# One query matrix for the dense layer, and attention dots taken from the accumulator banks, in a four-layer graph kernel

## The chip, the cores and the metric

The kernel runs on all 8 cores of one Trainium2 chip. The batch of 16 graphs is split, two graphs to a core, and every core holds all weights; no core talks to another. The metric is the device time of the slowest core in microseconds (us).

## What is computed

Each graph has 512 nodes with 256 features, `x`, and an adjacency matrix of 512 x 512. Four graph layers follow one another, each on the rectified layer norm of the running `x`, and each adds its result to `x`. Cut to what matters here:

```python
h = relu(layernorm(x));  x = x + L0(h)     # attention with 8 heads of 32, masked softmax, relu, Wo
h = relu(layernorm(x));  x = x + L1(h)     # three layers, see below
h = relu(layernorm(x));  x = x + L2(h)     # dense attention with a full score matrix, elu
h = relu(layernorm(x));  x = x + L3(h)     # rank-one attention, elu

# L1, for l in 0, 1, 2
si, sj = x @ attn_w[l, :d], x @ attn_w[l, d:]           # the attention dots
attn = softmax(mask(leaky(si[:, None] + sj[None, :] + attn_b[l])))
h = layernorm(x + attn @ x) * g1[l] + beta1[l]
x = layernorm(h + gelu(h @ W1[l] + b1[l]) @ W2[l] + b2[l]) * g2[l] + beta2[l]

# L2
h = x @ W.T + b
scores = (h @ attn) @ h.T                               # masked, softmax over the last axis
out = elu(softmax(scores) @ h)
```

## The kernel before

A core holds its two graphs as two streams, 0 and 1 (A and B in the prediction). Each stream's rows lie in four tiles of 128 nodes. Products that need more than fp16 are formed as three fp16 products of upper and lower halves (`mm3`, L404 to L408: upper x upper, upper x lower, lower x upper), so most tensors exist as a `_hi` and a `_lo` part, and each such split takes a ScalarE copy and a VectorE subtraction. The eight PSUM banks are two each of `U`, `Y`, `P` and `G`.

Every engine runs its own program and they meet in semaphores. The order of the work within an engine is written out by hand. First come the heads of layer L0, for both streams: a loop over steps `i` from -24 to 73. At step `i` from 0 to 63 TensorE forms the transposed scores of one head and column tile (L769, L771), ScalarE takes their exponential (L1168), and every fourth step a block is weighed with the values (L833). Row products (L756) run 24 tiles ahead of the scores, four tiles at each fourth step, and VectorE reduces each to its row maxima (L1401). `turn_top` (L794) sends the maxima of a group of 16 tiles to ScalarE and by a DMA into the key stacks, where the first score of that group waits for them. At step 30 VectorE copies stream 0's mask (`copy_mask`, L509), into the place where GpSimd splits the weights `W1[0]` and `W1[1]` (`split`, L657), and it waits until both are split. Weights come in twice, as fp32 by SyncE's queue and cast to fp16 by GpSimd's; the step at which a cast is issued stands in `CAST_AT`, that of a split in `SPLIT_START`.

From step 40 on a planner's result takes over: `ORDER`, a string of digits. Each stream's work after L0 is cut into 181 pieces by `yield` in a generator for each engine, and a digit says whose piece is next: stream 0, stream 1 or the heads (2). All engines follow the same string. Within an engine the pieces run strictly in that order, so a piece that waits holds up the other stream's pieces behind it.

The pieces that matter here:

- `forward` (one layer of L1's feed-forward): eight chunks of up product into a `U` bank (TensorE), gelu (ScalarE, L1282), subtraction for the lower half (VectorE, L1590), down product into the two `Y` banks, which are first seeded by a transpose (`seed`, L1008). Behind the last down product VectorE takes statistics from the `Y` banks (L1605), moments, and after a `yield` the centrings (L1610, which free the `Y` banks), the eight dots of the next layer (`dots`, L1455) on the centred rows, and the scaling by the inverse deviation (L1618), for which `row_scores` (L921, TensorE) waits.
- `rank1` and `tail`: row scores, masked maxima (L1513), Prelu and Exp, transposes of the probabilities (L959), their split (L1262, L1538), the weighing (`mm3` into `G`) and the sums (L1548).
- `dense` (L2): twelve products for `h` into `U`; ScalarE adds the bias twice, into `tT` in fp32 and `hT_hi` (L1294); VectorE forms `hT_lo` (L1642); TensorE turns `tT` back (L1058) into `G`, for the values; twelve products for `h @ attn`; ScalarE and VectorE split them (L1306, L1649); then 24 products for the scores and a masked maximum (L1653).
- `elu_tiles`: per tile VectorE scales (L1667), takes the minimum with zero (L1670), ScalarE the exponential (L1271), VectorE joins them (L1677) and adds to `x` (L1680).

## Time and profile before

| what | value |
|---|---|
| time before, median of 3 runs | 491.34 us (490.65 to 491.88) |
| the profiled execution, its time | 491.78 us |
| its span, from first to last instruction, on the slowest core | 490.0 us |
| spans of the eight cores | 481.2 to 490.0 us |
| mean granted clock of TensorE on the slowest core | 0.928 |
| TensorE busy with products | 390.5 us, 80% |
| VectorE busy | 318.4 us, 65% |
| ScalarE busy | 252.0 us, 51% |
| GpSimd busy | 81.6 us, 17% |

All rows below are of core 5, the slowest, unless they say otherwise. PE is TensorE, PEld its weight loads, DVE is VectorE, ACT ScalarE, POOL GpSimd, SP SyncE. A row of the timeline gives start, duration, engine, line, operation, written tile <- read tiles, shapes and count; what stands in square brackets is how long the engine sat idle before it and who ended that. The granted clock is a share of full speed: 1.00 is 2.4 GHz and 0.50 is 1.2 GHz, so a mean between them is a mixture of the two.

### The profile page before, as it was taken

Reading aid. Unit: us, or ns where it says so; the run is one execution under the profiler, and the core shown is the slowest. Engines: PE = TensorE matmul, PEld = TensorE weight load, DVE = VectorE, ACT = ScalarE, POOL = GpSimd, SP = SyncE. Lnnn points to the kernel's source line nnn. Section 1 sums busy time; section 2 is a strip of 40 time slices with the busy share of each in tenths; the row PEclk is TensorE's granted clock in tenths of the full one; section 3 lists DMA queues with packets and bytes.
Section 4 is the critical chain, followed back from the end, with each engine's and each line's share of the span. In section 5 each row is a group of like instructions: output and inputs, shape, how many; then the busy total and the mean of one; then the engine's idle time right before and its main releaser. Section 6 shows DMA issues by size and latency. Waiting matters only on the chain.

```text
span 490.0 us, 7461 instructions; the slowest of 8 cores (481.2 to 490.0 us)
## 1 busy us (share of the span) xinstructions
PE 390.5 (80%) x2626; PEld 241.8 (49%) x2626; DVE 318.4 (65%) x937; ACT 252.0 (51%) x454; POOL 81.6 (17%) x95
## 2 busy tenths in 40 slices
PE   5868877858988569989569988868998977788674
PEld 5432232214326347746457645656764644547464
DVE  5985733435524964594698577498447496859677
ACT  2433435424765274546666464738363537454682
POOL 3220700160020043401024101020000010000000
PEclk9976999959999779999989999959999989999799
DMA  7469798802000034030003000000000000000001
GB/s 220 124 147 224 146 106 180 253 3 86 2 0 2 0 45 128 1 88 0 1 1 45 1 0 2 0 1 0 2 2 0 1 0 2 0 1 1 1 11 76
DMA packets 22788, 23.33 MB, mean 48 GB/s; under 512 B 7120, under 2 KB 18656, under 8 KB 22496
## 3 DMA queue, kind: packets, MB, share of 16 engines
q1 hardware_dynamic: 18144, 19.44, 14.7%
q0 software_dynamic: 4480, 3.41, 5.6%
q8 instruction: 21, 0.34, 0.3%
q14 instruction: 15, 0.12, 0.1%
q10 hardware_dynamic: 128, 0.02, 0.0%
HBM read 23.09 MB, written 3.15 MB: 54 GB/s over the span
## 4 chain that ended last, share of the span: by engine, by line
PE 44%; DVE 22%; issue 15%; ACT 11%; DMA 5%; POOL 2%; SPq 0%; ACTq 0%; POOLq 0%; DVEq 0%
PE U L406 5%; PE U L408 4%; PE U L407 4%; PE Y L833 3%; DMA weights_hi<-in_L_gnn_W 3%; PE Y L406 3%; PE Y L408 3%; PE Y L407 3%; PE G L406 3%; PE G L408 3%; PE G L407 3%; DVE arena L1538 2%; DVE arena L1610 2%; ACT probs L1252 2%; DVE probs L1455 2%
## 5 line engine op out<-in xcount | busy, mean ns | idle before, releaser
L1590 DVE TENSOR_TENSOR arena<-U,arena 128x512 f16<-128x512 f32 x48 | 33.2, 691 | 59.3 <-ACT U L1282 59.0
L1282 ACT ACTIVATE arena<-U,b_col 128x512 f16<-128x512 f32 x48 | 33.0, 687 | 63.9 <-PE Y L408 56.6
L1168 ACT ACTIVATE arena<-U 128x512 f32<-128x512 f32 x64 | 36.3, 596 | 52.3 <-PE U L771 51.0
L394 POOL TENSOR_TENSOR rstd<-ve,minus_half 128x4 f32<-128x4 f32 x20 | 20.2, 1012 | 250.7 <-DVE mean_neg L523 250.7
L406 PE MATMUL Y<-weights_hi,arena 128*128 128x256 f16 x192 | 52.3, 272 | 2.9 <-DVE arena L1590 2.0
L406 PE MATMUL U<-hT_hi,weights_hi 128*128 128x512 f16 x120 | 46.4, 386 | 8.5 <-DVE arena L1590 5.1
L408 PE MATMUL Y<-weights_hi,arena 128*128 128x256 f16 x192 | 52.3, 273 | 0.0
L407 PE MATMUL Y<-weights_lo,arena 128*128 128x256 f16 x192 | 52.3, 272 | 0.0
L406 PE MATMUL G<-arena 128*128 128x256 f16 x160 | 45.4, 284 | 1.6 <-DVE arena L1548 1.5
L407 PE MATMUL U<-hT_lo,weights_hi 128*128 128x512 f16 x120 | 46.0, 383 | 0.0
L408 PE MATMUL U<-hT_hi,weights_lo 128*128 128x512 f16 x120 | 45.8, 382 | 0.0
L407 PE MATMUL G<-arena 128*128 128x256 f16 x160 | 45.4, 284 | 0.0
L408 PE MATMUL G<-arena 128*128 128x256 f16 x160 | 45.3, 283 | 0.0
L959 PE MATMUL P<-ident,probs 128*128 128x128 f32 x160 | 25.3, 291 | 21.0 <-DVE arena L1538 19.1
L1538 DVE TENSOR_TENSOR arena<-P,arena 128x512 f16<-128x512 f32 x40 | 27.2, 683 | 17.0 <-ACT arena L1262 17.0
L959 PEld LDWEIGHTS P<-ident,probs 128*128 128x128 f32 x160 | 19.1, 149 | 26.3 <-issue 22.0
L1282 ACT ACTIVATE U<-U,b_col 128x512 f32<-128x512 f32 x48 | 31.3, 652 | 0.0
L1262 ACT ACTIVATE arena<-P 128x512 f16<-128x512 f32 x40 | 22.7, 587 | 13.2 <-PE P L959 13.0
L771 PE MATMUL U<-probs,ident_bf 128*128 128x512 bf16 x64 | 25.3, 396 | 0.0
L406 PEld LDWEIGHTS U<-hT_hi,weights_hi 128*128 128x128 f16 x120 | 11.9, 99 | 24.2 <-issue 8.2
L406 PEld LDWEIGHTS Y<-weights_hi,arena 128*128 128x128 f16 x192 | 18.8, 98 | 9.0 <-ACT U L1282 2.8
L1252 ACT ACTIVATE probs<-probs,less_top 128x512 f32<-128x512 f32 x32 | 22.6, 710 | 0.0
(253 smaller groups left out, 898.7 us busy)
## 6 DMA issues: line engine op xcount, KB each, us to landing
arena<-in_L_gnn_W SPq DMA_DIRECT2D x4, 1024.0 KB, 6.6
weights_hi<-in_L_gnn_W POOLq DMA_DIRECT2D x6, 512.0 KB, 8.4
qk_parts<-arena SPq DMA_DIRECT2D x8, 256.0 KB, 9.6
mask_self<-in_L_gnn_W SPq DMA_DIRECT2D x2, 1024.0 KB, 10.3
arena<-qk_parts SPq DMA_DIRECT2D x12, 128.0 KB, 2.8
x<-in_x SPq DMA_DIRECT2D x2, 512.0 KB, 8.0
z<-in_adj SPq DMA_DIRECT2D x1, 1024.0 KB, 10.2
probs<-in_adj SPq DMA_DIRECT2D x1, 1024.0 KB, 7.4
```

The lines of the kernel that those rows point to most:

```text
L394: nc.gpsimd.tensor_tensor(rstd[:, s, :], ve[:, s, :], minus_half[:, :], ALU.pow)\
L406: nc.tensor.matmul(dst, ah, bh, start=start, stop=False, skip_group_check=True)
L407: nc.tensor.matmul(dst, ah, bl, start=False, stop=False, skip_group_check=True)
L408: return nc.tensor.matmul(dst, al, bh, start=False, stop=stop, skip_group_check=True)
L771: nc.tensor.matmul(bank[:, :], ident_bf[:, :], MASK_T[s][:, j, :], start=False, stop=True, skip_group_check=True).then_inc(sT_ps, 1)
L959: last = nc.tensor.transpose(PB[t % 2][:, j * P:j * P + P], PR[:, s, t, j * P:j * P + P], ident[:, :])
L1168: nc.scalar.activation(PT[:, i % (2 * HG), :], U[i % 2][:, :], ACT.Exp, scale=SCALE)\
L1252: nc.scalar.activation(PR[:, s, t, :], PR[:, s, t, :], ACT.Exp, bias=less_top[:, s, t:t + 1], accum_out=RSUM[:, s, 0, t:t + 1]).then_inc(p ...
L1262: nc.scalar.activation(PTH[:, t, :], PB[t % 2][:, :], ACT.Copy).then_inc(pt_hi[s], 1)
L1282: nc.scalar.activation(dst, U[c % 2][:, :], ACT.Gelu, bias=b1_col[:, l, c:c + 1]).then_inc(g_ready[s], 1)
L1538: v.tensor_tensor(PTL[:, i, :], PB[i % 2][:, :], PTH[:, i, :], ALU.subtract)\
L1590: v.tensor_tensor(GL[:, c % 2, :], U[c % 2][:, :], GH[:, c % 2, :], ALU.subtract)\
```

## The change

Five things change.

1. **The query matrix is formed once.** Since the softmax does not see a term that is the same along a row, the scores of L2 can be formed from `xr`, the rectified norm, by one matrix `W.T attn W` and one vector. In the heads, at steps 38 and 39, TensorE forms that matrix in fp32 (`query_half_product`, `query_product`), times 16 to keep its lower half exact enough, and the vector `u_col` with it; ScalarE and VectorE split it into the weights' place. `dense` then needs one product of twelve parts for the query with `u_col` as bias, the values by one product in normal layout (`to_N`, 24 products of 256 columns), and the scores against `xr`. The bias `b` is added in ELU, since the weights of a softmax sum to one. The cast and split of `attn` go.
2. **Dots from the banks.** For layers two and three of L1 the dots are taken of the raw rows in the `Y` banks, with `g2` multiplied into the attention vectors beforehand, and then corrected by mean times a constant. Four stand between statistics and moments, four behind the moments, ahead of the `yield`; the corrections, the scaling and then the centrings behind it.
3. **Rows earlier in the heads.** From step 8 on a quad of row tiles every three steps, so that the last row tile falls to step 31 in place of 39; the maxima's transfers at -6, 9, 21, 33 in place of -6, 10, 26, 42.
4. **Loads and masks.** The load, cast and split of `W1[1]` move behind the rows; `copy_mask` of stream 0 stands at step 36 and waits only for the split of `W1[0]`; on SyncE's queue the return of stream 1's queries and keys and the load of `W2[0]` come ahead of the constants.
5. **ELU** takes `relu(-x)` and `exp` of its negative on ScalarE, and VectorE adds `max(x, 0)` to the sum directly, one VectorE instruction fewer a tile. GpSimd's power waits for the variance alone. `ORDER` is another.

The diff, cut to its core:

```diff
+QUADS_AT = (0, 4, 8, 11, 14, 17, 20, 23, 26, 29)
-TOP_AFTER = -6
+TOP_AT = (-6, 9, 21, 33)
+SPREAD_AFTER = (TAKE_AFTER + 4, TAKE_AFTER + 3, TAKE_AFTER + 4, TAKE_AFTER + 3)
-COPY_MASK_AT = (LAST_TILE - 34, LAST_TILE - 6)
+COPY_MASK_AT = (LAST_TILE - 28, LAST_TILE - 6)
+QUERY_AT = FIRST_WOVEN - 2
+QUERY_UNIT = 16.0
 ORDER = (
...
-dense_steps = steps("XU", "XG", "GUH", "PGUH", "PGH", "PG")
+dense_steps = steps("UH", "UGH", "PGH", "PGH", "PG", "")
-SPLIT_START = [(2, 2), (5, 4), (15, 4), (20, 4)]
+SPLIT_START = [(2, 1), (5, 4), (20, 4), (52, 4)]
...
 def copy_mask(s):
-    dve.wait_ge(w_lo, LO_DONE[W_UP + 1])
+    dve.wait_ge(w_lo, LO_DONE[W_UP])
...
 # SyncE, behind load_weight(W_UP, 0, W1[0], ...)
+sp.wait_ge(top_ready, 1)
+sp.dma_start(KS[1][K_STACK:K_STACK + 1, :, :], KS[0][K_STACK:K_STACK + 1, :, :]).then_inc(stack_in[0][1], 16)
+for m in range(2):
+    bounce_out(sp, 1, m)
+sp.wait_ge(bounced[1], 16 * 4)
+for m in range(2):
+    bring(1, m)
+sp.wait_ge(row_max, 2 * TILES)
+load_weight(W_DOWN, 0, W2[0], loaded["down"])
 load_const(a_bc[:, 0:L1N, :, :], bcast(attn_w.rearrange("l (a d) -> l a d", a=2)))
...
-sp.wait_ge(w_lo, LO_DONE[W_UP])
-load_weight(W_UP + 1, 0, W1[1], loaded["up"])
...
 sp.wait_ge(w_lo, LO_DONE[W_DOWN])
 sp.wait_ge(row_max, LAST_TILE)
+load_weight(W_UP + 1, 0, W1[1], loaded["up"])
+sp.wait_ge(w_lo, LO_DONE[W_UP + 1])
 load_weight(W_DOWN + 1, 0, W2[1], loaded["down"])
...
 # TensorE, at step QUERY_AT, and query_product (of QHALF, behind its copy) at the step after
+def query_half_product():
+    pe.wait_ge(loaded["tail"], 16 * 2)
+    pe.wait_ge(l2b_in, 16)
+    for i in range(ND):
+        free.wait(f"G{i}")
+    for m in range(ND):
+        for k in range(ND):
+            a = SLOT[W_TAIL][:, 2 * D + k * D + m * P:2 * D + k * D + m * P + P]
+            first, end = m == 0 and k == 0, k == ND - 1
+            nc.tensor.matmul(GB[0][:, m * D:m * D + D], a, SLOT[W_TAIL][:, k * D:k * D + D],
+                             start=first, stop=end, skip_group_check=True)
+            last = nc.tensor.matmul(GB[1][:, m:m + 1], a, l2b_col[:, k:k + 1], start=first, stop=end,
+                                    skip_group_check=True)
+    last.then_inc(query_ps, 1)
...
 # ScalarE, one and two steps later
+nc.scalar.activation(QHALF, GB[0][:, :], ACT.Copy).then_inc(query_half, 1)
+nc.scalar.activation(WH[:, W_TAIL, 512:1024], GB[0][:, :], ACT.Copy, scale=QUERY_UNIT).then_inc(query_hi, 1)
...
 # TensorE, dense
-pe.wait_ge(wT_lo, 1)
+pe.wait_ge(query_lo, 2)
 for m in range(ND):
     free.wait(f"U{m}")
-    to_T(U[m], s, W_TAIL, 0, m).then_inc(h2_ps[s], 1)
-    free.by(f"U{m}", (h2_f[s], 2 * (m + 1)))
-yield
-for t in range(NT):                              # the transposes of tT into G
...
+    to_T(U[m], s, W_TAIL, 1, m).then_inc(ha_ps[s], 1)
     free.by(f"U{m}", (ha_lo[s], m + 1))
+yield
+pe.wait_ge(wT_lo, 1)
+for i, last in enumerate(to_N(GB, "G", s, W_TAIL, 0)):
+    last.then_inc(hn_ps[s], 1)
+    free.by(f"G{i}", (xlo_ready[s], USE_L2 + 1))
 yield
 pe.wait_ge(ha_lo[s], ND)
 # the scores as before
...
 # VectorE, end of forward
 for t in range(NT):
     v.bn_stats(stats[:, s, t, :], summed(t)).then_inc(stat_done[s], 1)
+if l < L1N - 1:
+    dots(s, l + 1, sml[:, s, 1, :], 1, summed)
 moments(s, 3 + 2 * l)
+if l < L1N - 1:
+    dots(s, l + 1, sml[:, s, 0, :], 0, summed)
 yield
+if l < L1N - 1:
+    n = dots_of(l + 1)
+    dve.wait_ge(var_ready[s], 2 * (3 + 2 * l + 1))
+    for a in range(2):
+        dve.wait_ge(dot_done[s], n - 3)
+        v.scalar_tensor_tensor(sml[:, s, a, :], mean_neg[:, s, :], g2_dots[:, l, a:a + 1], sml[:, s, a, :],
+                               ALU.mult, ALU.add).then_inc(dot_done[s], 1)
+    dve.wait_ge(dot_done[s], n - 1)
+    dve.wait_ge(rstd_ready[s], 3 + 2 * l + 1)
+    v.tensor_tensor(sml[:, s, 0:2, :], sml[:, s, 0:2, :],
+                    rstd[:, s:s + 1, :].to_broadcast([P, 2, NT]), ALU.mult).then_inc(dot_done[s], 1)
 for t in range(NT):
     v.scalar_tensor_tensor(XN[s][:, t, :], summed(t), mv[:, s, t, 0:1], g2_bc[:, l, :],
                            ALU.subtract, ALU.mult).then_inc(y_ready[s], 1)
 dve.wait_ge(y_ready[s], NT * (3 + 2 * l + 1))
 if l < L1N - 1:
-    for a in (1, 0):
-        dots(s, l + 1, sml[:, s, a, :], a)
...
 # ELU: ScalarE
+nc.scalar.activation(RES[s][:, t, :], XN[s][:, t, :], ACT.Relu, scale=-1.0).then_inc(mn_ready[s], 1)
-nc.scalar.activation(RES[s][:, t, :], RES[s][:, t, :], ACT.Exp).then_inc(ex_ready[s], 1)
+nc.scalar.activation(RES[s][:, t, :], RES[s][:, t, :], ACT.Exp, scale=-1.0).then_inc(ex_ready[s], 1)
 # ELU: VectorE
-v.tensor_scalar(RES[s][:, t, :], XN[s][:, t, :], 0.0, None, ALU.min).then_inc(mn_ready[s], 1)
+v.scalar_tensor_tensor(X[s][:, t, :], XN[s][:, t, :], 0.0, X[s][:, t, :], ALU.max, ALU.add)
...
```

In the new `ORDER` the pieces around the hand-overs stand as follows. Stream 0's last pieces of its first `tail` come ahead of stream 1's entry into layer one. At the end of a `forward` of stream 0 in layers one and two the order is: its last down product, the first piece of stream 1's `forward`, its statistics piece, stream 1's first subtraction, its centring piece, stream 1's next pieces with the seed. In L2 stream 0's first dense piece stands ahead of the closing pieces of stream 1's third `forward`, and its second piece behind them.

## Rows read from the trace of the kernel before

**Rows 1.** The head of the page: span, and the spread of the cores.
```profile
span 490.0 us, 7461 instructions; the slowest of 8 cores (481.2 to 490.0 us)
```

**Rows 2.** Stretches: length, busy us (instructions) of each engine, granted clock, DMA share, GB/s.
```profile
core 5: us, PE busy (x) PEld busy (x) DVE busy (x) ACT busy (x) POOL busy (x), PEclk, DMA share, GB/s
96.00:108.00 12.00, 6.13 (x25) 1.18 (x26) 4.68 (x11) 1.54 (x3) 10.51 (x13) 0.61 0.12 40
160.00:177.00 17.00, 6.70 (x36) 5.00 (x35) 15.64 (x59) 7.90 (x16) 5.07 (x5) 0.71 0.00 0
177.00:396.00 219.00, 189.55 (x1325) 134.59 (x1325) 144.78 (x443) 121.37 (x204) 36.91 (x37) 0.96 0.09 18
```

**Rows 3.** Timeline of the heads: GpSimd's split, the mask copy, TensorE's two waits.
```profile
70.09 0.38 PE L769 MATMUL U<-arena 97*128 97x512 f16 x1 [3.13 <-issue]
95.97 4.49 POOL L657 TENSOR_TENSOR weights_lo<-mask_self,weights_hi 128x512 f16<-128x512 f32 x4 [35.41 <-DMA mask_self<-in_L_gnn_W]
100.49 1.63 DVE L509 COPY mask_self<-mask 128x2048 bf16<-128x2048 bf16 x1 [6.41 <-POOL weights_lo L657]
102.79 0.60 PE L756 MATMUL G<-arena 32*128 32x512 f16 x1 [4.57 <-DVE nmin L1401]
```

**Rows 4.** Timeline of SyncE's queue: stream 1's parts fetched, then `W1[1]`.
```profile
82.00 0.32 SPq L580 DMA_DIRECT2D weights_hi<-qk_parts  x1
...
87.56 0.43 SPq L571 DMA_DIRECT2D mask_self<-in_L_gnn_W  x1
```

**Rows 5.** fp32 passes in the chain, two groups of the page, TensorE at step 40.
```profile
12.30 1.56 PE G L861 x14
...
L1590 DVE TENSOR_TENSOR arena<-U,arena 128x512 f16<-128x512 f32 x48 | 33.2, 691 | 59.3 <-ACT U L1282 59.0
L1168 ACT ACTIVATE arena<-U 128x512 f32<-128x512 f32 x64 | 36.3, 596 | 52.3 <-PE U L771 51.0
...
116.37 0.39 PE L769 MATMUL U<-weights_hi,weights_lo 97*128 97x512 f16 x1 [1.03 <-ACT arena L1168]
```

**Rows 6.** Timeline where stream 0's forward ends, and one wait where stream 1's does.
```profile
210.84 1.42 DVE L1605 BATCH_NORM_STATS2 stats<-Y 128x6 f32<-128x256 f32 x4
213.84 1.65 DVE L1610 SCALAR_TENSOR_TENSOR arena<-Y,mv,g_bc 128x256 f32<-128x256 f32 x4
215.64 1.06 PE L1008 MATMUL Y<-ident,tT 128*128 128x128 f32 x8 [0.19 <-DVE arena L1610]
218.41 0.17 DVE L1618 TENSOR_TENSOR small<-small,rstd 128x8 f32<-128x8 f32 x1
218.63 1.16 PE L921 MATMUL P<-ident,small 128*128 128x128 f32 x8 [0.62 <-DVE small L1618]
...
246.09 1.09 PE L959 MATMUL P<-ident,probs 128*128 128x128 f32 x4 [3.50 <-DVE arena L1538]
```

**Rows 7.** Timeline of L2: first product and first score of both streams.
```profile
393.85 0.38 PE L406 MATMUL U<-hT_hi,weights_hi 128*128 128x512 f16 x1 [0.15 <-issue]
399.02 1.23 DVE L1625 TENSOR_TENSOR x<-x,arena 128x1024 f32<-128x1024 f32 x1
399.25 1.97 PE L1058 MATMUL G<-ident,tT 128*128 128x128 f32 x8 [2.65 <-ACT hT_hi L1294]
406.43 0.39 PE L406 MATMUL P<-hT_hi,arena 128*128 128x512 f16 x1 [1.68 <-DVE arena L1649]
420.97 0.38 PE L406 MATMUL U<-hT_hi,weights_hi 128*128 128x512 f16 x1
433.14 0.39 PE L406 MATMUL P<-hT_hi,arena 128*128 128x512 f16 x1 [1.42 <-DVE arena L1649]
```

**Rows 8.** Groups of instructions: busy us, mean ns of one, idle before.
```profile
L1558 DVE BATCH_NORM_STATS2 stats<-arena 128x6 f32<-128x256 f32 x24 | 9.4, 414 | 0.0
L1605 DVE BATCH_NORM_STATS2 stats<-Y 128x6 f32<-128x256 f32 x24 | 8.5, 418 | 3.3 <-PE Y L408 3.3
L1271 ACT ACTIVATE arena<-arena 128x256 f32<-128x256 f32 x16 | 6.7, 416 | 11.5 <-DVE arena L1670 11.3
L1670 DVE TENSOR_SCALAR arena<-arena 128x256 f32<-128x256 f32 x16 | 4.7, 294 | 0.5
```

More of the change, by code:

```diff
@@ L63 @@
 ROW_LEAD = TILES + 8
+QUADS_AT = (0, 4, 8, 11, 14, 17, 20, 23, 26, 29)
+ROW_AT = tuple(range(-ROW_LEAD, 0)) + tuple(QUADS_AT[0] + i for i in range(HG)) + tuple(QUADS_AT[1] + i for i in range(HG)) \
+    + tuple(at + i for at in QUADS_AT[2:] for i in (0, 1, 2, 2))
 K_STACK = 3 * DK
@@ L352, in group_at, with spread_at @@
             return k if c == 0 and 0 <= k < GROUPS else None
+        def spread_at(i):
+            return next((k for k in range(GROUPS) if i == TILES * k + SPREAD_AFTER[k]), None)
         def turn_banks(s, u):
@@ L853, in output, with query_product @@
                                 free.by(f"{name}{t // 2}", (x1_ready[s], t // 2 + 1))
+                    def query_half_product():
[12 more added lines that the diff above has]
+                        last.then_inc(query_ps, 1)
+                    def query_product():
+                        pe.wait_ge(query_half, 2)
+                        for m in range(ND):
+                            for k in range(ND):
+                                first, end = m == 0 and k == 0, k == ND - 1
+                                nc.tensor.matmul(GB[0][:, m * D:m * D + D], QHALF[:, k * D + m * P:k * D + m * P + P],
+                                                 SLOT[W_TAIL][:, k * D:k * D + D], start=first, stop=end,
+                                                 skip_group_check=True)
+                                last = nc.tensor.matmul(GB[1][:, m:m + 1], SLOT[W_TAIL][:, k * D + m * P:k * D + m * P + P],
+                                                        bA[:, k:k + 1], start=first, stop=end, skip_group_check=True)
+                        last.then_inc(query_ps, 1)
+                        for i in range(ND):
+                            free.by(f"G{i}", (query_lo, 2))
                     pe.wait_ge(ident_ready, 6)
@@ L1658, in dense @@
                             yield
+                    yield
                 def elu_tiles(s, i):
```

174 lines of the change are left out of this document (86 added, 88 removed).

## Prediction, made before the result was known

> **What bounds the kernel now.** I first read the head of the page: the span of the slowest core and the spread of the eight [rows 1]. Then the busy times by stretch [rows 2], to see which engine paces which part. TensorE paces most of it, but not evenly. From 177 to 396 us (three layers of both streams) it works 189.55 us of 219. From 160 to 177 us, where the heads have ended and stream 1 enters layer one, it works 6.70 of 17 while VectorE works 15.64. And in one stretch of the heads, 96 to 108 us, it works 6.13 of 12 at a mean granted clock of 0.61. So I priced each part of the change only where TensorE starves, or where the change lengthens TensorE's own work. Below, A is stream 0 and B is stream 1.
>
> The waits in the heads come next [rows 3]. VectorE's copy of the mask waited 6.41 us for GpSimd's split of the second up-weight, which waited for its load. Behind the copy lay a row maximum, and TensorE waited 4.57 us for that. Before, at 70.09, TensorE had waited 3.13 us ahead of the first score of the second head group.
>
> **Heads, what is taken away.** The copy now needs only the split of the first up-weight and stands at step 36, after the last row tile (step 31). Its own 1.63 us then holds up no row product. The wait of 4.57 us goes, and with it the slow clock behind it (0.61 over that stretch). Bounds: the wait alone (4.6), and the wait with the 12 us stretch brought to its 6.13 us of work and less, as at full clock (9). The other cores end up to 8.8 us earlier [rows 1], so the slowest core after need not be the one that lost most here. I take -6.5. On SyncE's queue the constants move behind the return of B's queries and keys and behind the load of W_DOWN, and the load of the second up-weight, issued at 87.56 in the midst of the heads, moves behind the last row maximum [rows 4]. B's parts, fetched from 82.00 on, then come some 20 us earlier. The constants are wanted at step 36, past 102.79 [rows 3], and their transfers start some 20 us later than before; they should have landed well ahead. If that cover were gone, GpSimd's seed addition would wait and B's and A's first dots behind it. The casts that move on GpSimd's queue (second up-weight to step 40, splits to 52 to 55) are wanted only by A's second layer. The 3.13 us wait is either for the maxima's transfer, now one step earlier in a lighter stretch (-4 with its clock), or stays (0); I take -2. Another -1 is for the last two transfers of maxima, five and nine steps earlier.
>
> **Heads, what is added.** The query matrix is formed at steps 38 and 39 in fp32. Fourteen fp32 passes of 128 columns took 1.56 us [rows 5], 0.111 each, so a pass of 256 columns is 0.223, and an fp32 product takes two. Eight products: 8 x 2 x 0.223 = 3.6 us. The eight one-column products have no row; 16 passes at between 0.03 and 0.111 us give 0.4 to 1.8, and I take 0.8, nearer to the short end since a column streams little. Nothing covers this: TensorE's queue at steps 38 to 40 is scores, and the next ones stand behind it. It also waits twice. The second product needs ScalarE's copy, which stands behind the exponential of step 39: 0.60 [rows 5] and as much for the copy, with 0.3 for signals = 1.5. A's output product needs the banks back: exponential, copy and a subtraction of VectorE, 0.60 + 0.60 + 0.7 [rows 5] + 0.4 for signals = 2.3. One wait of 1.03 us at 116.37 [rows 5] falls under it. Together 3.6 + 0.8 + 1.5 + 2.3 - 1.0 = +7.2 (5 to 10). The heads come to -6.5 - 2 - 1 + 7.2 = **-2.3**.
>
> **Dots from the banks.** The dots' number does not change, 8 for each stream in two layers. What moves is the order on VectorE behind a finished down product. Before: statistics (from 210.84), moments, a yield, four centrings (213.84 + 1.65 = 215.49, which free the Y banks), eight dots, the scaling at 218.41 [rows 6]. So a dot takes (218.41 - 215.49) / 8 = 0.36 us, and the moments some 0.6 of the 1.6 between the statistics' end at 212.26 and the centrings. After: statistics, four dots, moments, four dots in one piece of 1.4 + 1.4 + 0.6 + 1.4 = 4.8 us, and only behind the yield three small corrections (0.5) and the centrings. The row scores wait less: they stood 0.62 us for the scaling [rows 6]. But the next stream's first subtraction out of U stands behind the long piece, and its seed, which began at 215.64 right behind the centrings, gets its banks later. With the down product ended at t: U is free at t + 5.8 in place of t + 3.5, Y at t + 8.1 in place of t + 5.3. TensorE then starves for 4.3 us in place of 1.6. That is +2.7 where A's forward hands over to B's, twice: **+5.4** (0 to 11). Where B's hands over to A's attention, VectorE's sum alone counts, +0.5 each, **+1**. Bounds of a dot that reads a bank, which has no row: statistics read banks in 418 ns and SBUF in 414 [rows 8], so no difference. The Trainium skill, page "VectorE: DVE Perf Modes", section "The TRN2 errata", gives a read of a bank 62 cycles more at 0.96 GHz; by that 32 dots would cost an estimated 2.1 us more, and the trace's 418 against 414 does not bear that out.
>
> **The weave.** From 160 to 177 us A's last subtraction and aggregation now come ahead of B's entry, 1.6 us of VectorE out of the chain to A's turn, and the moments stand ahead of B's row maxima, which hides GpSimd's power of 1.0 us. **-2.5** (-6 to 0). Elsewhere I find the two orders alike and take nothing.
>
> **Dense layer.** Before: 12 wide products, four ScalarE passes with the bias, 8 transposes, 12 wide products, the scores. After: 12 wide, 24 of half width (the same columns), the scores. TensorE's work shrinks by the transposes alone; the chain is what shortens. From the first product to the first score A took 406.43 - 393.85 = 12.6 us and B 433.14 - 420.97 = 12.2, with waits of 2.65 and 1.68 us in A's and one of 1.42 ahead of B's scores [rows 7]. After, 5.2 us of products is the least. In A the two corrections of the query stand on VectorE behind the close of B's forward, which ended with an addition at 399.02 + 1.23 = 400.25 [rows 7]: 1.4 us more and the scores start near 401.9, **-4.5** (-2 to -5). In B they stand behind one tile of A's ELU: from -4 to -7, **-6**.
>
> **ELU.** Per tile VectorE loses the minimum (294 ns) and ScalarE gains a rectification like its exponential (416 ns) [rows 8]. VectorE paces the tiles: with some overlap of one instruction's end with the next 16 x 0.21 = 3.4 us are saved, half of it on the path, **-1.5** (-3.4 to +0.5, if ScalarE's extra step is the late one). The Trainium skill, page "ScalarE: Activation LUTs", section "Rules for kernel authors", would leave relu and min on VectorE; by its rule this edit costs an estimated 16 x 0.12 = 2 us. The durations agree with it, but VectorE is the fuller engine here.
>
> **Sum.** -2.3 + 5.4 + 1 - 2.5 - 10.5 - 1.5 = -10.4. The profiled execution took 491.78 us (span 490.0 and 1.8 around it), so 481.4; the median of the runs is 491.34, 0.4 lower. Forecast **481 us**, own range 476 to 486.
>
> **Rivals.**
> *The new order closes more waits than I saw.* From 160 to 177 us TensorE is idle for 17 - 6.70 = 10.3 us [rows 2], and where B's forward ends beside A's attention it waited 3.50 us in one go [rows 6], by an estimate 14 us at four such places. If a third of the 24 goes and the hand-over of the dots is covered, -8 in place of +3.9: 469 us. For it: VectorE idles elsewhere. Against: its sum there does not shrink. Chance 0.18.
> *The dense layer gives little.* The products taken out come back as narrow ones, and if the corrections stay behind VectorE's closes in both streams, A gives 2 and B 2.5: -4.5 in place of -10.5, 487 us. For it: in A VectorE was in fact the late one. Against: B's chain was last and ran through ScalarE. Chance 0.20.
> *Slower: the undivided piece of dots starves TensorE, and its clock falls with it.* Place: all four ends of a forward in layers one and two. The 4.57 us wait was followed by slow clock [rows 2, 3]. Price: 2.7 of wait and some 3 of slow work at each, 4 x 5.7 = 22.8 in place of the 6.4 counted: 498 us; with half of the slow work, 4 x 4.2 = 16.8 and 492, no change. It decides if the granted clock falls at all four places. Against: the wait of 3.50 us beside A's attention [rows 6] is of that kind, and the whole stretch kept a mean clock of 0.96 [rows 2]. Chance 0.08. That leaves 0.54 for the forecast.
>
> **Chances.** About 0.3% (1.5 us) is what a measurement of this kernel can tell from no change. Faster: 0.53 of the forecast, 0.18 and 0.16 of the dense rival = 0.87; within 0.3%: 0.01, 0.04 of the dense rival and 0.01 of the last = 0.06; slower 0.07, the rest of the last. The range of 470 to 489 leaves out the lower half of the first rival and the upper side of the last.
>
> **What would show it.** VectorE's mask copy without a wait, and no wait of TensorE over 3 us between 85 and 105 us; two short waits of 1.5 and 2.3 us around the fp32 products, and 4 to 5 us of those; in dense 5 to 8 us from the first product to the first score; and a later seed (L1008) where B's forward follows A's. I am wrong if the fp32 products take twice that, if the granted clock falls where a forward ends, or if the end of the heads comes later than before.

## The result: 0.4% faster where 2.1% was forecast

The changed kernel takes 490.98 us (median of 20 runs), the kernel before 492.35 in the same session: a ratio of 0.9958, 95% interval 0.994 to 0.9975, or 2.1 us (1.2 to 3.0). The forecast was 481 us with a range of 470 to 489. Ratios, here and below, leave out runs that took over 1.5% more than the fastest of their kernel or in which half of the cores ran at a lower clock: four of the changed kernel's 20 (492.4 to 498.3 us) and one of the 20 before (525.6). By the medians of all runs the gain is 1.4 us. The profiled execution, 486.53 us, is the fastest of the 20, so profile against profile shows more (491.78 to 486.53) than the medians do; a second profile of the changed kernel (e12, below) is nearer to its usual run.

The profile after. First the head of its page, answering [rows 1].

```profile
span 484.6 us, 7577 instructions; the slowest of 8 cores (478.7 to 484.6 us)
```

In this execution the cores stand closer together, 478.7 to 484.6 in place of 481.2 to 490.0; over the 20 runs they spread by 8.8 us in the mean, as in the profile of before. Next the same three stretches as [rows 2], of core 7, the slowest (the third by its own marks).

```profile
core 7: us, PE busy (x) PEld busy (x) DVE busy (x) ACT busy (x) POOL busy (x), PEclk, DMA share, GB/s
96.00:108.00 12.00, 9.79 (x67) 2.94 (x70) 3.58 (x12) 6.19 (x13) 0.87 (x4) 1.00 0.27 89
160.00:177.00 17.00, 6.20 (x45) 5.25 (x44) 15.41 (x57) 5.34 (x10) 5.19 (x5) 0.68 0.00 0
176.80:396.30 219.50, 187.26 (x1300) 133.91 (x1301) 140.97 (x445) 122.69 (x211) 37.64 (x35) 0.95 0.09 18
```

The stretch of the heads that worked 6.13 of 12 us at a clock of 0.61 works 9.79 at 1.00. Between 160 and 177 us TensorE starves as before. The timeline of the heads after, core 7, which answers to [rows 3] and to the fp32 rows of [rows 5]:

```profile
86.08 0.25 ACT L1216 ACTIVATE tops<-P 16x128 f16<-16x128 f32 x1
86.47 0.63 PE L836 MATMUL P<-ident,weights_lo 128*128 128x128 f32 x4 [0.93 <-ACT tops L1216]
...
88.50 0.69 DVE L1486 TENSOR_TENSOR hT_lo<-P,hT_hi 128x512 f16<-128x512 f32 x1 [0.66 <-ACT hT_hi L1269]
...
89.25 0.39 PE L776 MATMUL P<-arena 32*128 32x512 f16 x1 [1.39 <-DVE hT_lo L1486]
...
105.56 0.66 PE L825 MATMUL P<-ident,weights_lo 128*128 128x128 f32 x4 [1.64 <-ACT weights_lo L1257]
...
106.43 0.63 DVE L527 COPY mask_self<-mask 128x2048 bf16<-128x2048 bf16 x1
...
109.86 0.59 PE L886 MATMUL G<-z 128*128 128x256 f32 x2
...
114.17 0.70 PE L898 MATMUL G<-z 128*128 128x256 f32 x2 [1.18 <-ACT z L1232]
...
116.67 0.28 PE L901 MATMUL G<-bA,z 128*128 128x1 f32 x2
...
118.61 0.69 DVE L1459 SCALAR_TENSOR_TENSOR weights_lo<-G,weights_hi 128x512 f16<-128x512 f32 x1 [1.47 <-ACT weights_hi L1235]
119.45 0.27 PE L424 MATMUL G<-weights_hi,hT_hi 128*128 128x256 f16 x1 [2.05 <-DVE weights_lo L1459]
```

The mask's copy (L527) waits for nothing, and no wait reaches 3 us, as forecast. The query's two waits are 1.18 and 2.05 us (forecast 1.5 and 2.3). What had no place in the forecast stands above the copy: three waits of 0.93, 1.39 and 1.64 us, at the spreading of the inverse sums (L836), at a row product whose bank the subtraction for the spreading still reads (L776), and at the turning of the sums (L825). Now the end of stream 0's forward, the timeline that answers to [rows 6]:

```profile
213.51 1.41 DVE L1660 BATCH_NORM_STATS2 stats<-Y 128x6 f32<-128x256 f32 x4
214.84 0.40 DVE L1502 CUSTOM_DVE_ANT_0 z<-Y,a_bc 128x256 f32<-128x256 f32 x1
...
215.17 0.42 DVE L1502 CUSTOM_DVE_ANT_0 z<-Y,a_bc 128x256 f32<-128x256 f32 x1
...
215.52 0.42 DVE L1502 CUSTOM_DVE_ANT_0 z<-Y,a_bc 128x256 f32<-128x256 f32 x1
...
218.88 0.39 PE L424 MATMUL U<-hT_hi,weights_hi 128*128 128x512 f16 x1 [3.05 <-DVE arena L1645]
...
219.21 1.65 DVE L1680 SCALAR_TENSOR_TENSOR arena<-Y,mv,g_bc 128x256 f32<-128x256 f32 x4
...
221.00 1.06 PE L1062 MATMUL Y<-ident,tT 128*128 128x128 f32 x8 [0.65 <-DVE arena L1680]
```

TensorE waits 3.05 us for the subtraction behind the piece of dots, and the seed (L1062) starts 7.5 us behind the statistics in place of 4.8. Last, the dense layer of both streams, TensorE's timeline that answers to [rows 7]:

```profile
399.40 0.38 PE L424 MATMUL U<-hT_hi,weights_hi 128*128 128x512 f16 x1
...
407.17 0.39 PE L424 MATMUL P<-hT_hi,arena 128*128 128x512 f16 x1 [2.40 <-DVE arena L1706]
...
423.19 0.38 PE L424 MATMUL U<-hT_hi,weights_hi 128*128 128x512 f16 x1
...
428.40 0.38 PE L424 MATMUL P<-hT_hi,arena 128*128 128x512 f16 x1
```

From the first product to the first score: 7.8 us for A (12.6 before) and 5.2 for B (12.2), as forecast (5 to 8).

**Where the time went.** The kernel is cut at five marks read from each core's timeline: the first exponential of the heads (L1168 before, L1206 after), the last one, A's turn into layer one, A's turn ahead of the dense layer (both L418 before, L436 after), and the last instruction of the computing engines, some 2.4 us ahead of the span's end. Means of the eight cores, us:

| stretch | before | after | after again (e12) | change | forecast |
|---|---|---|---|---|---|
| start | 40.0 | 40.4 | 40.2 | +0.4 | 0 |
| heads | 102.5 | 106.6 | 106.4 | +4.1 | -2.3 |
| entry to the layers | 29.8 | 27.1 | 27.1 | -2.7 | -2.5 |
| layers | 214.2 | 219.4 | 220.4 | +5.2 (+6.2) | +6.4 |
| dense layer to end | 96.7 | 85.8 | 85.8 | -10.9 | -12.0 |
| end | 483.3 | 479.4 | 479.9 | -3.8 (-3.4) | -10.4 |

The heads are the one stretch with the wrong sign, and they hold 6.4 of the 6.6 us between the last two columns. The heads end 147.0 us into the span where it was 142.5, which is one of the signs by which the prediction called itself wrong. The mark between entry and layers needs care: TensorE's first seed of A's layer one comes 11.0 us behind A's turn before, 12.5 after and 13.1 in e12 (means), so 1.5 to 2.1 us of what the entry gains is lost again just behind the mark, ahead of any dot. Core 5 of before, to set beside e12's cores below:

```profile
176.51 1.97 PE L418 MATMUL G<-ident,y 128*128 128x128 f32 x8 [3.50 <-DVE y L531]
...
187.42 1.04 PE L1008 MATMUL Y<-ident,tT 128*128 128x128 f32 x8
```

### The profile page after: what moved, and what is told of

Read it like the earlier page. It is cut to its first block, busy times and chain, and to the rows that moved or that the text cites. A ratio compares the mean times of both kernels' runs of the same rounds, so it can differ in the third digit from the quotient of the medians.

```text
span 484.6 us, 7577 instructions; the slowest of 8 cores (478.7 to 484.6 us)
## 1 busy us (share of the span) xinstructions
PE 392.4 (81%) x2666; PEld 247.7 (51%) x2666; DVE 313.0 (65%) x936; ACT 254.7 (53%) x464; POOL 82.2 (17%) x93
## 4 chain that ended last, share of the span: by engine, by line
PE 55%; DVE 21%; ACT 13%; issue 7%; DMA 1%; POOL 1%; ACTq 0%; DVEq 0%; POOLq 0%
PE Y L853 6%; PE U L424 4%; PE U L426 4%; PE U L425 4%; PE Y L424 4%; PE Y L426 4%; PE Y L425 4%; PE G L424 3%; PE G L426 3%; PE G L425 3%; PE U L789 2%; ACT arena L1206 2%; PE U L791 2%; DVE probs L1502 2%; ACT probs L1297 2%
## 5 line engine op out<-in xcount | busy, mean ns | idle before, releaser
L1206 ACT ACTIVATE arena<-U 128x512 f32<-128x512 f32 x64 | 36.6, 597 | 48.5 <-PE U L791 47.9
L424 PE MATMUL U<-hT_hi,weights_hi 128*128 128x512 f16 x112 | 43.0, 384 | 12.5 <-DVE arena L1645 7.9
L424 PE MATMUL G<-arena 128*128 128x256 f16 x160 | 44.8, 280 | 2.7 <-DVE arena L1603 2.7
L426 PE MATMUL G<-arena 128*128 128x256 f16 x160 | 44.8, 280 | 0.0
L425 PE MATMUL G<-arena 128*128 128x256 f16 x160 | 44.8, 280 | 0.0
L425 PE MATMUL U<-hT_lo,weights_hi 128*128 128x512 f16 x112 | 42.7, 381 | 0.0
L426 PE MATMUL U<-hT_hi,weights_lo 128*128 128x512 f16 x112 | 42.7, 381 | 0.0
L677 POOL TENSOR_TENSOR weights_lo<-arena,weights_hi 128x512 f16<-128x512 f32 x20 | 24.2, 1232 | 29.2 <-DMA weights_hi<-in_L_gnn_W 15.0
L424 PEld LDWEIGHTS U<-hT_hi,weights_hi 128*128 128x128 f16 x112 | 10.9, 98 | 26.8 <-DVE arena L1645 10.3
```

What stands on the lines that cost most here:

```text
L424: nc.tensor.matmul(dst, ah, bh, start=start, stop=False, skip_group_check=True)
L425: nc.tensor.matmul(dst, ah, bl, start=False, stop=False, skip_group_check=True)
L426: return nc.tensor.matmul(dst, al, bh, start=False, stop=stop, skip_group_check=True)
L677: nc.gpsimd.tensor_tensor(lo, src, hi, ALU.subtract).then_inc(w_lo, 1)
L1206: nc.scalar.activation(PT[:, i % (2 * HG), :], U[i % 2][:, :], ACT.Exp, scale=SCALE)\
```

## The experiments

Ratios are against the kernel before, run beside each on the same chip. Stretches are means of the eight cores of the profiled execution, one for each kernel.

### Heads

**e5: the mask's part alone, in the kernel before.**

```diff
-COPY_MASK_AT = (LAST_TILE - 34, LAST_TILE - 6)
+COPY_MASK_AT = (LAST_TILE - 28, LAST_TILE - 6)
...
-        LATE = (W_DOWN + 1, W_UP + 2, W_DOWN + 2)
+        LATE = (W_UP + 1, W_DOWN + 1, W_UP + 2, W_DOWN + 2)
...
-                dve.wait_ge(w_lo, LO_DONE[W_UP + 1])
+                dve.wait_ge(w_lo, LO_DONE[W_UP])
...
                 sp.wait_ge(row_max, LAST_TILE)
+                load_weight(W_UP + 1, 0, W1[1], loaded["up"])
...
```

> The kernel before with one part of the change alone: the second up-weight is loaded behind the last row maximum, and the mask's copy stands at step 36 and asks for the first up-weight only; row products and maxima keep their places. Theory A (the wait at the mask's copy was of different length on each core, 4.57 us of TensorE on the slowest and 2.1 on the first, so it is the mean of the cores and not the worst one that sets what is saved): the mean of the cores falls by 2 to 4 us, the run by 3 to 5, to 487 to 489. Rival B (the forecast's own step): 6.5 us in the slowest core, the run 485 to 486. Rival C (the wait is handed on to another stop in the heads): less than 1.5 us.

Measured: 487.05 us, ratio 0.9945 (0.992 to 0.997). The heads fall from 102.5 to 96.3 us, every other stretch stays within 0.2. Core 0's copy starts without a wait:

```profile
106.68 0.69 DVE L509 COPY mask_self<-mask 128x2048 bf16<-128x2048 bf16 x1
```

So 6.2 us of the heads from profile to profile, the size of the forecast's 6.5. Over the runs of that session the mean of the cores falls by 4.5 us (484.0 in 19 runs of before, 479.5 in nine of e5's ten), a little more than theory A's 2 to 4, and the run's 487.05 is theory A's 487 to 489, not rival B's 485 to 486. The wait did differ by core. In the timelines of before TensorE stood behind the copy for 1.9, 2.6, 0, 3.1, 5.1, 4.6, 3.2 and 3.0 us on cores 0 to 7, with a stretch at 1.2 GHz around it on the seven that waited; in e5 neither is there. The slowest core ends 5.1 us earlier, the run's median 3.1.

**e2: the changed kernel without the forming of the query.**

```diff
-                        if i == QUERY_AT:
-                            query_half_product()
-                        if i == QUERY_AT + 1:
-                            query_product()
...
-                            act.wait_ge(query_ps, 2)
-                            nc.scalar.activation(WH[:, W_TAIL, 512:1024], GB[0][:, :], ACT.Copy, scale=QUERY_UNIT)\
+                            act.wait_ge(loaded["tail"], 16 * 2)
+                            nc.scalar.activation(WH[:, W_TAIL, 512:1024], SLOT[W_TAIL][:, 512:1024], ACT.Copy, scale=QUERY_UNIT)\
...
```

> The changed kernel without the forming of the query matrix: no products in fp32, no copies between them; the dense layer takes L2attn in its place (so this part of the computation is left out), with the same ScalarE copy and VectorE subtraction reading SBUF. Theory A (all of the forming lies on TensorE's path in the heads, waits included): the stretch from the exponential of step 36 to the last one falls from 42.9 us to about 35, and the run by 6 to 8 us, to 483 to 485. Rival B (what follows the heads is set by VectorE, and TensorE idles there for 10 us anyway, so that an earlier end of the heads is lost in the weave): the heads end 7 us earlier and the run falls by less than 3 us.

Measured: 480.86 us, ratio 0.9806 (0.9755 to 0.986). Heads 99.2 us, 7.4 less; the 7.2 of the forecast was right, and all of it reached the end. But 99.2 is still 2.9 above the 96.3 of e5, which has the mask's part and neither the query nor the moved row products, maxima and spreading. These moves, forecast at -3, cost +2.9. (e2 also has the new order of pieces from step 40 on and the other order of transfers on SyncE's queue; 2.5 of the 2.9 us stand ahead of step 40.)

**e11 and e8: the moved row products and maxima.** e11 changes one number, e8 the last groups of row products too.

```diff
-TOP_AT = (-6, 9, 21, 33)
+TOP_AT = (-6, 9, 25, 33)
```

```diff
-QUADS_AT = (0, 4, 8, 11, 14, 17, 20, 23, 26, 29)
+QUADS_AT = (0, 4, 8, 11, 14, 17, 20, 24, 27, 30)
-TOP_AT = (-6, 9, 21, 33)
+TOP_AT = (-6, 9, 25, 34)
```

> The changed kernel with one number changed: the transpose of the third group's maxima at step 25 in place of 21. Theory A (two separate collisions: its bank P1 is still being copied when the spreading of the inverse sums wants it at step 22, 0.92 us; and the row products of step 23 meet the spreading, 1.39 us): the first wait goes and the second stays, heads 0.5 to 1.2 us shorter, the run within 1.5 us of the changed kernel. Rival B (the second wait only follows from the first): both go, 2.3 us.

> The changed kernel with the last four groups of row products a step later each, the first of them away from the spreading of the inverse sums (24, 27, 30 in place of 23, 26, 29), and the transposes of maxima at steps 25 and 34 in place of 21 and 33. Theory A (the row products moved earlier ran into banks that the spreading of the inverse sums still held: waits of 0.9 and 1.4 us of TensorE at steps 22 and 23): both go, and the heads from step 16 to step 36 fall from 33.8 to 31 to 32 us, the run by 1.5 to 2.5. Rival B (the exponentials pace the heads there, the waits only show where it is felt): less than 0.8 us.

Measured: e11 489.06 us, ratio 0.9971 (0.994 to 1.000), heads 105.1; e8 486.46, ratio 0.9927 (0.990 to 0.9955), heads 104.1. TensorE's timeline of core 1 at the row product, e11:

```profile
87.31 0.38 PE L776 MATMUL P<-arena 32*128 32x512 f16 x1 [1.39 <-DVE hT_lo L1486]
```

and e8:

```profile
86.30 0.39 PE L776 MATMUL P<-arena 32*128 32x512 f16 x1 [0.96 <-DVE hT_lo L1486]
```

In e11 the wait of 0.92 us at L836 is gone and that of 1.39 stays, as theory A has it: two separate collisions over the P banks. In e8 the second does not go, as was expected, but shrinks to 0.96, and the one at L825 shrinks from 1.64 to 0.63. Together e8 takes back 2.3 us of the heads (against e12), most of the 2.9. In the run e11 shows no clear gain over e12 (0.9971 against 0.9981); e8 does.

**e3: the query's two steps set apart.**

```diff
-QUERY_AT = FIRST_WOVEN - 2
+QUERY_AT = FIRST_WOVEN - 6
-                        if i == QUERY_AT + 1:
+                        if i == QUERY_AT + 3:
                             query_product()
...
-                        if i == QUERY_AT + 2:
+                        if i == QUERY_AT + 4:
                             act.wait_ge(query_ps, 2)
...
```

> The changed kernel with the two steps of forming the query set apart: first product at step 34, second at 37, taken at 38, where the changed kernel has 38, 39 and 40, so that scores of TensorE stand between a product and what waits for its copy. Theory A (the two waits of 1.2 and 2.0 us at 113 and 117 us are TensorE's own loss): both fall under 0.5 us, the heads end 2.5 to 3.5 us earlier, the run 487 to 488.5. Rival B (the exponentials queue behind the copies, and TensorE waits for them by as much): the heads end less than 1 us earlier, and the run stays within 1.5 us of 491.

Measured: 484.77 us, ratio 0.9903 (0.987 to 0.994), heads 102.5, 4.1 less. Of the query's waits one of 0.69 us is left (TensorE, core 1), and the wait at L825 is covered as well, which is why more was gained than expected:

```profile
110.67 0.27 PE L424 MATMUL G<-weights_hi,hT_hi 128*128 128x256 f16 x1 [0.69 <-DVE weights_lo L1459]
```

### Layers

**e1, e7 and e6: dots and order undone, each alone and together.** e1 puts the dots behind the centrings again; e7 takes the order of before from A's turn into layer one to A's dense layer; e6 does both.

```diff
-                    if l < L1N - 1:
-                        dots(s, l + 1, sml[:, s, 1, :], 1, summed)
                     moments(s, 3 + 2 * l)
-                    if l < L1N - 1:
-                        dots(s, l + 1, sml[:, s, 0, :], 0, summed)
                     yield
...
                     if l < L1N - 1:
+                        for a in (1, 0):
+                            dots(s, l + 1, sml[:, s, a, :], a, lambda t: XN[s][:, t, :])
...
```

> The changed kernel with one part undone: the eight dots of layers two and three stand behind the four centrings again and read XN, as in the kernel before; everything else, the weave too, stays. Theory A (the undivided piece of bank dots makes TensorE wait at the hand-over from A's forward to B's): the two waits of 3.04 us at 215.8 and 295.5 us fall to about 0.8, the slow clock behind 295 us goes, and the layers (A's first turn to A's turn ahead of the dense layer) go from 219.5 us to 214 to 215.5; the run 485 to 487.5 against 491. Rival B (the waits are covered elsewhere and the new weave is what lengthens the layers): the layers stay at 218 to 219.5 and the run within 1.5 us of 491.

> The changed kernel with the order of the pieces in the layers as in the kernel before, the dots staying in their one piece out of the banks. Theory A (the piece of dots itself costs: 4.8 us of VectorE ahead of the next stream's subtraction): the waits of 3.0 us where B's forward follows A's stay, and the layers take 217 to 220 us (mean of the cores). Rival B (the new order of pieces costs, and the bank dots are harmless): the layers take 214 to 216.

> The changed kernel with dots and weave of the layers undone together: the eight dots behind the centrings, and the order of the pieces between A's first turn and A's entry to the dense layer as in the kernel before; heads, dense layer and ELU as changed. The dots undone alone left the layers at 222.0 us (mean of the cores), with new waits of 3.2 and 4.2 us at the row scores. Theory A (dots and order belong together; the pair of before is the faster one): the layers fall from 219.4 to 214 to 215, the run to 484 to 486 in the same runs in which the kernel before takes 490.2. Rival B (something else of the change lengthens the layers, for instance transfers of weights that now run later): the layers stay above 218 and the run at 488 or more.

Measured: e1 489.96 us, ratio 1.0001 (0.997 to 1.003), layers 222.0. e7 490.95, ratio 1.0025 (1.000 to 1.005), layers 221.5. e6 483.69, ratio 0.9867 (0.983 to 0.990), layers 214.9. In e1 the waits of 3 us at the hand-over go, but the layers fit neither expectation: the new order asks for the row scores (L975) before the later dots are done, and TensorE waits there for the scaling behind them, in layer two's case for one more subtraction behind that (core 0):

```profile
298.37 1.86 PE L975 MATMUL P<-ident,small 128*128 128x128 f32 x7 [3.19 <-DVE small L1667]
...
331.52 1.83 PE L975 MATMUL P<-ident,small 128*128 128x128 f32 x7 [4.16 <-DVE arena L1587]
```

In e7, with the order of before, the hand-over waits stay, as theory A has it, and the layers are longer still than its 217 to 220 (core 1):

```profile
219.80 0.61 PE L424 MATMUL U<-hT_hi,weights_hi 128*128 128x512 f16 x1 [3.04 <-DVE arena L1645]
...
302.34 0.39 PE L424 MATMUL U<-hT_hi,weights_hi 128*128 128x512 f16 x1 [3.04 <-DVE arena L1645]
```

In e6 both are short (core 1), as in [rows 6]:

```profile
216.58 0.39 PE L424 MATMUL U<-hT_hi,weights_hi 128*128 128x512 f16 x1 [0.81 <-DVE arena L1639]
...
218.24 1.06 PE L1062 MATMUL Y<-ident,tT 128*128 128x128 f32 x8 [0.19 <-DVE arena L1659]
...
221.23 0.93 PE L975 MATMUL P<-ident,small 128*128 128x128 f32 x6 [0.62 <-DVE small L1667]
```

So between e6 and e7, which differ by the dots alone (their place, and the corrections that go with it), the dots cost 6.6 us of the layers and some 7 of the run. Beside e12 (220.4), which has the dots and the new order, the new order gives 1.1 of it back. e1 by itself would have acquitted them: undoing one half of a pair that was fitted together showed the misfit, not the half's price.

**e12 and e13: the changed kernel again, and with work put into the two hand-over waits.**

```diff
-KEEP_WARM = {}
+KEEP_WARM = {("up", 1, 0): 12, ("up", 1, 1): 12}
...
+                        if c == 2:
+                            keep_warm("up", s, l)
                         free.wait(f"U{c % 2}")
```

> The changed kernel itself once more, beside the next three. In its first profile the layers took 219.3 to 219.5 us on all eight cores, and that execution (486.53 us) was the fastest of 20 with a median of 490.98. Theory A (behind the wait of 3.04 us in layer one the clock falls in most executions, and the first profile was one where it did not): in this profile the layers take 221.5 to 222.2 us on several cores, the granted clock near 212 to 218 us is 0.6 to 0.7 there, and the mean of the cores is 483 to 485. Rival B (the spread comes from the start of the kernel or from the heads): the layers take 219.3 to 219.6 again on all cores and only the heads' end differs.

> The changed kernel with twelve products of 128x512 put on TensorE into a bank that nobody reads, in each of the two waits of 3.04 us where B's forward follows A's (they add no result). Theory A (what those waits cost beyond their own length is the slow clock behind them): the granted clock near 215 and 295 us stays at 1.00, the layers take 217.5 to 219.0 us on all cores, against 220.5 to 221.5 in the other kernels with these waits, and the run is 1.5 to 3 us shorter than the changed kernel beside it. Rival B (the slow clock costs nothing there because VectorE paces the stretch): the layers stay within 0.7 us of the changed kernel's.

Measured: e12 489.15 us, ratio 0.9981 (0.9956 to 1.0005); e13 487.28, ratio 0.9903 (0.986 to 0.994; by the medians of all runs 0.995, which is 1.9 us under e12). In e12 five cores take 219.3 to 219.6 us for the layers and three 221.8 to 222.2. The 10 us behind A's turn and the stretches around the two waits, on a core of either kind (columns as above, the granted clock third from the end):

```profile
core 0: us, PE busy (x) PEld busy (x) DVE busy (x) ACT busy (x) POOL busy (x), PEclk, DMA share, GB/s
173.30:183.30 10.00, 8.55 (x49) 6.41 (x50) 4.43 (x9) 9.13 (x19) 3.66 (x4) 0.84 0.45 55
206.00:226.00 20.00, 14.90 (x100) 9.60 (x101) 14.08 (x44) 8.87 (x14) 7.91 (x6) 1.00 0.16 53
286.00:306.00 20.00, 15.48 (x91) 10.15 (x90) 14.58 (x52) 8.13 (x12) 3.14 (x2) 0.91 0.00 1
...
core 7: us, PE busy (x) PEld busy (x) DVE busy (x) ACT busy (x) POOL busy (x), PEclk, DMA share, GB/s
170.50:180.50 10.00, 9.11 (x33) 5.84 (x34) 3.56 (x7) 7.88 (x17) 4.63 (x4) 0.53 0.44 53
206.00:226.00 20.00, 15.37 (x93) 9.42 (x91) 13.88 (x44) 8.04 (x13) 6.81 (x5) 0.91 0.17 53
```

A's turn and the first seed of its layer one, core 0 and then core 7:

```profile
173.29 1.97 PE L436 MATMUL G<-ident,y 128*128 128x128 f32 x8 [5.91 <-DVE y L549]
...
185.78 1.04 PE L1062 MATMUL Y<-ident,tT 128*128 128x128 f32 x8
...
170.53 1.97 PE L436 MATMUL G<-ident,y 128*128 128x128 f32 x8 [6.13 <-DVE y L549]
...
184.81 1.04 PE L1062 MATMUL Y<-ident,tT 128*128 128x128 f32 x8
```

and the two waits in e13, core 0:

```profile
206.00:226.00 20.00, 17.15 (x110) 10.71 (x110) 14.21 (x45) 8.64 (x13) 7.45 (x6) 1.00 0.18 53
286.00:306.00 20.00, 18.08 (x117) 11.20 (x116) 15.96 (x55) 8.91 (x14) 3.13 (x2) 1.00 0.00 1
```

The wait in layer one is followed by a stretch at 1.2 GHz on three cores and not on the other five, and the layers of those three take 2.1 to 2.9 us more. But most of that stands ahead of the wait. Behind A's turn the same three cores run at a granted clock of 0.53 to 0.55 over 10 us where the other five have 0.84 to 0.86, and their first seed comes 14.1 to 14.3 us behind the turn where it is 12.5 on the five: 1.6 to 1.8 us. The slow clock behind the wait itself adds about 0.6. Behind layer two's wait the clock falls on all eight cores.

With products in the waits the clock stays at 2.4 GHz in both places on all eight cores. The layers take 217.4 to 217.7 us on the five cores of e13 whose first seed comes 12.5 us behind A's turn, 2 less than e12's lower group, and 219.5 to 219.6 on the three where it comes 14.1, some 2.4 less than e12's upper group. So theory A holds for the clock, and its range (217.5 to 219.0), at its lower end, for five cores; what the other three have above it is from the entry. The slow clock behind layer two's wait costs some 2 us, that behind layer one's, where it falls, about half a us. (The profiled execution, 489.19 us, was one of e13's longer ones.)

### From the dense layer to the end

**e10, e14, e15: ELU, order, and both undone.** e10 has the minimum on VectorE and the two joins behind the exponential again; e14 the order of before from A's entry to the dense layer on; e15 both, so that only the dense layer is new there.

```diff
-                    nc.scalar.activation(RES[s][:, t, :], XN[s][:, t, :], ACT.Relu, scale=-1.0).then_inc(mn_ready[s], 1)
-                    act.wait_ge(mn_ready[s], NT * i + t + 1)
...
+                        v.tensor_scalar(RES[s][:, t, :], XN[s][:, t, :], 0.0, None, ALU.min).then_inc(mn_ready[s], 1)
...
```

> The changed kernel with the ELU as before: VectorE takes the minimum and joins in two steps behind the exponential, ScalarE has the exponential alone. Theory A (VectorE paces the tiles of the ELU, as the forecast has it): the stretch from A's turn ahead of the dense layer to the end goes from 85.8 us to 87 to 88.5. Rival B (ScalarE's extra step is the late one, and the gain of that stretch is all the dense layer's): it stays at 85.8 or falls.

> The changed kernel with the order of the pieces from A's entry to the dense layer on as in the kernel before; dense layer and ELU as changed. From A's turn ahead of the dense layer to the end the changed kernel takes 85.8 us, the one before 96.8. Theory A (the last part's new order does work of its own): 88 to 90 us, the run 2 to 4 longer than the changed kernel. Rival B (the gain is that of the dense layer and the ELU, in either order): 85.3 to 86.5.

> The changed kernel with order and ELU of the last part as before, so that only the dense layer differs there from the kernel before. Undoing the ELU alone, in the new order, gave 90.9 us for this part. Theory A (the forecast's step for the dense layer, 10.5 us, holds in the order of before, and 90.9 was an ELU in an order that doesn't suit it): 86 to 87.5 us. Rival B (the dense layer gives about half of what was forecast and the ELU the rest): 90 to 92 us. In between, 88 to 89.5, the order would matter with the old ELU.

Measured, dense layer to end: e10 90.9 us (run 494.37, ratio 1.0086, 1.006 to 1.0115), e14 85.1 (489.22, 0.9992, 0.996 to 1.003), e15 87.0 (489.78, 1.0000, 0.9965 to 1.0035). e10 lies above both of its expectations, e14 just under rival B's, and e15 in theory A's. So in the order of before the dense layer takes 96.7 to 87.0, -9.7, and the ELU 87.0 to 85.1, -1.9; the new order gives 0.7 of it back, and with the old ELU it costs 3.9. What in the new order meets the old ELU was not traced. VectorE's tiles at the end, e10 (core 3), from one scaling to the next:

```profile
483.99 0.48 DVE L1730 TENSOR_SCALAR arena<-G,rinv 128x256 f32<-128x256 f32 x1
484.50 0.29 DVE L1733 TENSOR_SCALAR arena<-arena 128x256 f32<-128x256 f32 x1
...
485.50 0.47 DVE L1730 TENSOR_SCALAR arena<-G,rinv 128x256 f32<-128x256 f32 x1
```

and in the changed kernel (core 7):

```profile
479.08 0.48 DVE L1732 TENSOR_SCALAR arena<-G,rinv 128x256 f32<-128x256 f32 x1
...
480.29 0.48 DVE L1732 TENSOR_SCALAR arena<-G,rinv 128x256 f32<-128x256 f32 x1
```

1.51 us a tile become 1.21, where tiles follow each other directly.

### The parts that pay, together

**e9** joins e6, e3 and e8.

> The three together: dots and order of the layers as before, the query's two steps set apart (first product at 34, second at 37, taken at 38), and the row products of e8. If each gains what it is expected to or has been measured to gain (5, 4.6 and 2 us) and the gains add up, the mean of the cores is 11 to 12 us under that of the changed kernel (484.0) and the run 478 to 480; if the heads' end is not what the rest waits for, 482 to 485.

Measured: 476.91 us beside 489.69, ratio 0.9736 (0.969 to 0.978), faster than both kernels and a little under the 478 to 480 of a full sum. Heads 100.1 us, layers 216.6, dense layer to end 84.8. The layers are 1.7 longer than e6's because A's first seed comes 13.7 us behind its turn (11.9 in e6); from that seed on they are alike, 202.9 in both.

```profile
span 476.1 us, 7555 instructions; the slowest of 8 cores (469.0 to 476.1 us)
```

## Why the forecast was wrong

**Heads, taken away: the step that failed.** The mask's copy was of the right size from profile to profile (-6.5; e5 -6.2). The two steps for the maxima, "-2" and "another -1", came out as +2.9 (e2 against e5), 5.9 us of the 6.6 missed. The wait of 3.13 us did go: it stood on five cores of before, 1.7 us in the mean of all, and on one core after, with 1.43. The waits for the later transfers of maxima, 1.4 to 2.9 us on four cores of before (0.98 in the mean), were already gone in e5, so the second step had nothing left to take away. And the forecast priced only what these moves would spare. The row products, now three steps apart where it was four, and the transposes of maxima use the same P and G banks as the turning and spreading of the inverse sums, and I had listed none of the new neighbours. At step 21 the maxima's transpose takes P1 one step ahead of the spreading, and at 23 the row products follow it; the trace shows 0.93 and 1.39 us there and 1.64 at L825, on every core. e11 takes the first away and e8 shortens the other two. The rows for that estimate were in the trace of before: each of these steps has its line, its bank and the instruction that frees it.

**Heads, added.** +7.2 forecast, +7.4 measured. The products ran from 109.86 to 112.40 and from 114.17 to 116.81, 5.2 us in place of 4.4. The waits, 0.6 shorter than forecast, made up for most of it.

**Dots.** +6.4 forecast, 6.6 from e6 to e7, in the order of before. The wait of TensorE rose from 0.81 to 3.05 us, by 2.24 where 2.7 was put; the slow clock behind layer two's wait, some 2 us, was not in the sum but in a rival, so the right size is in part luck. In the changed kernel the table's +5.2 (+6.2) holds the 1.5 to 2.1 us that are lost ahead of A's first seed; from that seed on the layers take 203.2 us before, 206.9 after and 207.3 in e12, so there dots and new order together cost 3.7 to 4.1. A dot out of a bank starts 0.35 us behind the one before it (215.17 to 215.52), as the eight out of SBUF did before (0.36 each, [rows 6]). The Trainium skill, page "VectorE: DVE Perf Modes", section "The TRN2 errata", would add 62 cycles for each; these rows don't bear that out.

**The slower rival** was half true. Its mechanism, slow clock behind the dots' piece, is there behind layer two's hand-over on every core and behind layer one's on some (e12), and e13 takes it away; a granted clock that falls where a forward ends was one of the prediction's signs of being wrong. Its price was too high: some 2 us in place of 3 at layer two's, about half a us at layer one's, and only at the two places where A hands over to B.

**Entry, dense layer, ELU.** -2.5 against -2.7 by the table's mark, but up to A's first seed the entry gains only 1.2 us (0.6 in e12), so the agreement is luck; why that seed comes later was not traced. -10.5 against -9.7; -1.5 against -1.9, less 0.7 for the new order. The Trainium skill, page "ScalarE: Activation LUTs", section "Rules for kernel authors", would keep the rectification on VectorE; from e15 to e14 moving it to ScalarE saves 1.9 us here, and a tile is shorter by 0.30 us, the length of the minimum that VectorE no longer takes.

**From the profile to the run.** The steps were summed on the slowest core of one execution, and the table compares single executions. The mean of the cores in the profiled one is 481.9 us, over the 20 runs 484.0; in the profile of before it is 485.7. So in the usual execution the mean falls by some 1.7 us, near the 1.4 of the medians, and not by 3.8; beside e12 it falls by 1.3 (484.4 in 24 runs of before, 483.1 in nine of e12). What the forecast missed is then some 8.7 us: 6.4 in the heads, and some 2 that the fastest of 20 executions did not show. e12's layers, about 1 longer than those of the first profile, are part of these; the rest was not traced.

## What to carry to other kernels

Price a moved step at its new place as carefully as at its old one: list who holds its buffers there, because a step that loses a wait can make two. Undo parts that were fitted to each other, such as an order of pieces and the work in them, together as well as one by one, or the misfit is read as a price. And where a wait of the pacing engine grows past what it was, look at several cores for its clock, not at one execution, and read what it costs from a mark right ahead of it: a lag that was there before is not its price.

## What was not expected of the hardware

In one execution of one program (e12), TensorE's granted clock over the first 10 us behind A's turn was 0.53 to 0.55 on three cores and 0.84 to 0.86 on the other five, behind waits of 6.13 us (core 7) and 5.91 (core 0) ahead of the turn. On the same three cores the wait of 3.05 us in layer one was followed by the lower clock, on the other five it was not (granted clock 0.91 against 1.00 over 20 us). What sets the three apart no run shows. An fp32 product of 256 columns with one of a single column behind it took 0.65 us (eight pairs in 5.2), where the forecast's estimate came to 0.55.
